# A low rank mix with tokens on partitions, the router's affine step on ScalarE, and relaid orders

## The chip, the core and the metric

The kernel runs on one core of a Trainium2 chip. The metric is the time of one execution in microseconds (us); the median of several runs stands for a kernel. Engines are named as in the profile: PE multiplies matrices, PEld loads its weights, DVE is VectorE, ACT is ScalarE, POOL is GpSimd, SP issues transfers.

## What is computed

Four batches of 512 tokens of width 512 go through four steps, each added to the running x. (1) A gated product in emulated int8 (each side scaled per column and per row, rounded, clipped): a layer norm of x against `fside` as gate and up weights, SiLU, and a second such product against the context `ctx`. (2) A router picks tokens and weighs a GELU feed-forward; here all tokens are picked, so each gets `sigmoid(score)` times its output. (3) A state space scan: the context is projected and convolved, and 16 states for each of 512 channels run over 512 tokens; the result is gated with SiLU of a layer norm of x. (4) A low rank mix of eight experts of rank 64:

```
h = relu(x @ W1 + b1);  alpha = softmax(h @ W2 + b2)          # 512 tokens x 8
vx = einsum("krd,bsd->bskr", V, x)                            # 512 tokens x 8 x 64
out = einsum("bsk,bskd->bsd", alpha, einsum("kdr,bskr->bskd", U, vx))
```

Scaling the 8 x 64 columns of `vx` by `alpha` and one product with U laid out as 512 x 512 gives the same.

## The kernel before, in words

Each engine has a list of stages, written out by hand in `ORDER` (L68 to L104), and walks it batch after batch (`walk`). A stage named in `LATE`, and the pieces of the scan from `SCAN_TAIL` = 53 on, belong to the batch before: an iteration does the end of batch b-1 and the start of batch b together. So there is a first half, three iterations and a last half. An engine runs its list strictly in order; `after(engine, counter, batch, n)` makes it wait for a semaphore that another engine (or itself) counts up.

The scan has 64 slots a batch, one for each state and 128 channels. For slot i ACT makes the decay (`decay`, L588, into two PSUM buffers), POOL the input product (`dbu`, L436, into a ring of eight), DVE the scan (L1163) and the product with C (`cmul`, L1157), POOL the sum into y (`add_up`, L461). POOL's piece i of `scan` issues the product of slot i+3 and then the sum of slot i-1. PE spreads rows of B and C over the partitions (`cast_b`, L791; L805); ACT copies B to SBUF. All other stages stand between scan pieces in the lists.

PE's other results go through four PSUM banks in two rings, one for early stages, one for late ones (`main_slot`, `released`): a stage waits until the one that had its bank was read.

The stages that the change and the prediction touch:
- **Quantization.** `cmax1`, `cmax2` reduce columns on DVE (L1180, L1260) to maxima of both sides; PE transposes them; `smooth1`, `smooth2` reduce again (L1189, L1193), floor, invert and multiply on a few columns (L1196 to L1200), POOL takes a root (`root`, L427), DVE floors (L1203) and inverts (L1205). `quant1`, `quant2` smooth both sides (L1216), take row maxima (L1218), make scales, and clip what ACT has rounded (L1229). PE then transposes; ACT copies. `cmax2` reduces the hidden activations and the context, `c_sb`.
- **Router.** `ln_f` on PE makes the score; ACT takes tanh (L674); DVE's `ln_f`, piece 2, makes `0.5 * tanh + 0.5` of 128x4 numbers (L1281), which `route` multiplies in (L1289). Gelu of the up products is `gelu0`, `gelu1` on ACT (L687), each in eight groups; a change between gelu and exp loads a table. `keep` (L521) scales the residual.
- **Mix.** PE transposes the normalized x (`xt_x`), ACT and DVE split it into high and low halves (L609, L1085), PE makes four hidden tiles (`hid`; three f16 products for one) and the logits (`mix`, L968), DVE the softmax. Then `mix_t` transposes the weights to 8 rows (PE, and ACT L650). For each of four tiles of rank columns `vx` spreads them to 128 rows with a matmul against `fan` (L983), ACT copies that (L661), and a split product gives V x with rank on partitions; `mixed` on DVE multiplies both (L1322). `out` needs all four tiles for every tile of tokens (L993); `add` adds to x.
- **Boundary.** ACT copies the transposed context (`ctx_t`, into `ctxT`, which shares memory with B's buffers), PE projects, DVE convolves, then `x_proj`, `dt_proj`, softplus (`soft`), the first quantization's maxima, and the late `gate_z`, `y_gate`, `y_add`, `ln_x`.
- **Weights.** In the first batch alone the weights are split into f16 halves: `weights` takes peaks on DVE (L1051, L1054), ACT scales (L494 to L498), POOL subtracts (L476).

## Time and profile before

| | |
|---|---|
| runs | 1173.35, 1174.12, 1179.70 us |
| median | 1174.12 us |
| profiled execution | 1179.79 us, span 1178.0 us |
| mean granted clock of PE | 0.849 |
| busy share of the span | PE 76%, DVE 74%, POOL 64%, ACT 56% |

The profile is of one execution. Its timeline lists instructions in order of time, with the idle time before each and who ended it; its groups add up the instructions of one line and shape; its windows give each engine's busy time in a stretch; its chain follows the waits back from the last instruction. Spans on POOL are rough, so its pace is better read from start to start.

### The profile page before, as it was taken

Reading aid. Unit: us, or ns where it says so; the run is one execution under the profiler, and the core shown is the slowest. Engines: PE = TensorE matmul, PEld = TensorE weight load, DVE = VectorE, ACT = ScalarE, POOL = GpSimd, SP = SyncE. Lnnn points to the kernel's source line nnn. Section 1 sums busy time; section 2 is a strip of 40 time slices with the busy share of each in tenths; the row PEclk is TensorE's granted clock in tenths of the full one; section 3 lists DMA queues with packets and bytes.
Section 4 is the critical chain, followed back from the end, with each engine's and each line's share of the span. In section 5 each row is a group of like instructions: output and inputs, shape, how many; then the busy total and the mean of one; then the engine's idle time right before and its main releaser. Section 6 shows DMA issues by size and latency. Waiting matters only on the chain.

```text
span 1178.0 us, 12058 instructions
## 1 busy us (share of the span) xinstructions
PE 890.8 (76%) x3972; PEld 497.3 (42%) x3972; DVE 870.4 (74%) x1062; ACT 661.6 (56%) x946; POOL 758.9 (64%) x671
## 2 busy tenths in 40 slices
PE   5521338788857889898858889797948889799388
PEld 2311227355334447364334447363334346364243
DVE  4777998786588898786578898777678898775401
ACT  2629257677727347667737347667636347764210
POOL 0258579998266479897365579896455679896100
PEclk9655658999887889898888899899878799899679
DMA  7302110000000006000100006000100004000000
GB/s 221 127 17 98 45 54 1 1 1 1 36 1 1 1 0 233 1 1 1 36 1 1 1 0 233 1 1 1 36 1 1 1 1 180 1 1 1 0 1 36
DMA packets 25640, 40.30 MB, mean 34 GB/s; under 512 B 7061, under 2 KB 9657, under 8 KB 25066
## 3 DMA queue, kind: packets, MB, share of 16 engines
q1 hardware_dynamic: 25578, 39.54, 9.8%
q8 instruction: 31, 0.51, 0.2%
q14 instruction: 31, 0.25, 0.1%
HBM read 35.34 MB, written 4.19 MB: 34 GB/s over the span
## 4 chain that ended last, share of the span: by engine, by line
POOL 33%; PE 24%; issue 18%; DVE 14%; ACT 9%; SPq 0%; DMA 0%; POOLq 0%; DVEq 0%; ACTq 0%
POOL y L461 13%; POOL ring L436 12%; PE main L755 9%; PE main L703 4%; PE main L940 3%; POOL delta L445 2%; POOL du L447 2%; DVE rm L1218 2%; POOL ring L443 2%; PE main L983 1%; PE main L785 1%; DVE ring L1163 1%; POOL w_hl L476 1%; PE main L968 1%; PE main L993 1%
## 5 line engine op out<-in xcount | busy, mean ns | idle before, releaser
L461 POOL TENSOR_TENSOR y<-y,ring 128x512 f32<-128x512 f32 x256 | 331.5, 1296 | 100.2 <-DVE ring L1157 99.9
L1163 DVE TENSOR_TENSOR_SCAN ring<-dA,ring 128x512 f32<-128x512 f32 x256 | 310.7, 1215 | 79.8 <-ACT dA L588 76.4
L436 POOL TENSOR_TENSOR ring<-du,Bs 128x512 f32<-128x512 f32 x256 | 329.7, 1290 | 5.5 <-ACT Bs L583 5.5
L588 ACT ACTIVATE dA<-delta,A_c 128x512 f32<-128x512 f32 x256 | 172.8, 686 | 149.1 <-DVE ring L1163 148.6
L940 PE MATMUL main<-late,fq 128*128 128x512 f32 x512 | 237.8, 621 | 6.9 <-ACT fq L687 6.9
L755 PE MATMUL main<-hb,w_hl 128*128 128x256 f16 x1536 | 183.0, 280 | 16.2 <-ACT fq L687 12.1
L1157 DVE TENSOR_TENSOR ring<-ring,bcC 128x512 f32<-128x512 f32 x256 | 169.2, 662 | 17.0 <-PE bcC L805 17.0
L755 PEld LDWEIGHTS main<-hb,w_hl 128*128 128x128 f16 x1536 | 152.2, 100 | 51.8 <-ACT fq L687 18.5
L940 PEld LDWEIGHTS main<-late,fq 128*128 128x128 f32 x512 | 102.8, 201 | 130.8 <-issue 117.4
L687 ACT ACTIVATE fq<-main,vecs,down_by 128x256 f32<-128x256 f32 x128 | 63.2, 562 | 8.4 <-PE main L755 7.9
L583 ACT ACTIVATE Bs<-bcB 128x512 f32<-128x512 f32 x64 | 37.1, 580 | 43.9 <-PE bcB L791 43.9
L588 ACT ACT_TABLE_LOAD x44 | 56.5, 1283 | 6.4 <-DVE up_by L1071 5.7
L805 PE MATMUL bcC<-bc,pick 96*128 96x512 bf16 x64 | 27.2, 424 | 42.9 <-DVE ring L1157 42.2
L993 PE MATMUL main<-UT,late 128*128 128x512 f32 x128 | 56.9, 594 | 3.2 <-DVE x L1327 3.2
L703 PE MATMUL main<-ident,xn 128*128 128x128 f32 x128 | 21.3, 316 | 49.2 <-DVE xn L1229 29.4
L755 PE MATMUL main<-late,V_hl 128*128 128x512 f16 x192 | 57.1, 461 | 1.8 <-DVE late L1322 1.8
L755 PE MATMUL main<-late,W_hl 128*128 128x512 f16 x192 | 50.9, 428 | 5.7 <-DVE late L1085 5.7
L687 ACT ACT_TABLE_LOAD x40 | 51.3, 1283 | 0.7
L1114 DVE SCALAR_TENSOR_TENSOR delta<-main,conv_c,delta 128x511 f32<-128x511 f32 (+2 forms) x48 | 35.6, 748 | 20.1 <-ACT delta L536 18.9
L771 PE MATMUL main<-Bs,in_T 128*128 128x512 f32 x64 | 38.6, 756 | 12.7 <-DVE delta L1114 9.7
L504 ACT ACTIVATE hb<-x,nmr_z,rs_z 128x512 f32<-128x512 f32 x16 | 12.1, 806 | 61.5 <-POOL nmr_z L419 61.4
L755 PEld LDWEIGHTS main<-late,V_hl 128*128 128x128 f16 x192 | 20.7, 115 | 47.9 <-issue 25.4
(220 smaller groups left out, 1288.8 us busy)
## 6 DMA issues: line engine op xcount, KB each, us to landing
late<-in_L_ffn_w_dram SPq DMA_DIRECT2D x5, 4096.0 KB, 13.9
x<-in_x_dram SPq DMA_DIRECT2D x4, 1024.0 KB, 6.3
fq<-in_fside_BxS2xS_dram SPq DMA_DIRECT2D x4, 1024.0 KB, 5.2
out_dram<-x SPq DMA_DIRECT2D x4, 1024.0 KB, 7.2
c_sb<-in_ctx_dram SPq DMA_DIRECT2D x4, 512.0 KB, 7.2
late<-in_L_ffn_V_dram SPq DMA_DIRECT2D x1, 1024.0 KB, 12.0
late<-in_L_ffn_U_dram SPq DMA_DIRECT2D x8, 128.0 KB, 5.5
y<-in_L_ffn_W_dram SPq DMA_DIRECT2D x1, 1024.0 KB, 5.9
```

The costliest lines, as they stand in the source:

```text
L436: nc.gpsimd.tensor_tensor(ring[:, i % RING, :], du[:, e, :], Bs[:, n % 2, :], ALU.mult).then_inc(sems["dbu"], 1)
L461: nc.gpsimd.tensor_tensor(y[:, e, :], y[:, e, :], ring[:, i % RING, :], ALU.add).then_inc(sems["ysum"], 1)
L583: nc.scalar.activation(Bs[:, n % 2, :], bcB[:], ACT.Copy).then_inc(sems["evB"], 1)
L588: nc.scalar.activation(dA[:, i % 2, :], delta[:, e, :], ACT.Exp, scale=A_c[:, e, n:n + 1]).then_inc(sems["exp"], 1)
L687: nc.scalar.activation(gT[:, f, :], src, ACT.Gelu_apprx_tanh, bias=b1_c[:, f:f + 1], scale=down_by[:, 0:1]).then_inc(sems[f"up{h}_a"], 1)
L703: return nc.tensor.transpose(dst, src, ident[0:src.shape[0], 0:src.shape[0]])
L755: m = nc.tensor.matmul(bank, left(a, k), right(c, k), start=(k == 0 and n == 0), stop=(k == DK - 1 and n == 2))
L771: m = nc.tensor.matmul(bank, in_T[:, k, e * P:(e + 1) * P], ctxT[:, k, :], start=(k == 0), stop=(k == CK - 1))
L940: m = nc.tensor.matmul(bank, gT[:, f, i * P:(i + 1) * P], w2_sb[:, f, :], start=False, stop=(f == FK - 1))
L993: m = nc.tensor.matmul(bank, xnd[:, j, i * P:(i + 1) * P], UT[:, j, :], start=(j == 0), stop=(j == T - 1))
L1157: nc.vector.tensor_tensor(r, r, bcC[:], ALU.mult).then_inc(sems["cmul"], 1)
L1163: nc.vector.tensor_tensor_scan(r, dA[:, i % 2, :], r, 0.0, ALU.mult, ALU.add).then_inc(sems["scan"], 1)
```

## The change

Parts: (a) the products with V now put tokens on partitions, so DVE multiplies by the weights as they lie; `mix_t`, `fan` and the copies of the spread weights go. The product is scaled, transposed by PE (`vt`, sixteen 128x128 transposes a batch), copied by ACT, and `out` takes one tile of tokens at a time. (b) `sig` is made by ACT right behind the tanh. (c) Small DVE instructions with one source get an odd number of columns (9, 5 or 3), the spare column set to one at the start. (d) The context's maxima come from `ctxT` at the boundary (`ctx_max`), with floor and reciprocal; `cmax2` and `smooth2` do the hidden side alone. (e) The lists of POOL, ACT, PE and DVE are laid out anew. SP's list does not change.

```diff
 def ln_f(b, when, piece):                                                  # ACT
...
+                    after(act, "ln_f_a", b, T + 1)
+                    nc.scalar.activation(sig[:], th4[:], ACT.Copy, bias=0.5, scale=0.5).then_inc(sems["ln_f_a"], 1)
...
 def scan_go(b, when, piece):                                               # ACT
...
+                after(act, "cx_v", b, 1)
...
+            def vt(b, when, j):
+                after(act, "vt_p", b, j + 1)
+                nc.scalar.activation(vxT[:, j, :], main[:, SLOT["vt", j], :], ACT.Copy).then_inc(sems["vt_a"], 1)
...
 def vx(b, when, j):                                                        # PE
-                if j == 0:
-                    after(pe, "mix_t_a", b, 1)
-                bank = main_slot("vx", 2 * j, b, pe, when)
-                nc.tensor.matmul(bank, fan[:, j * P:(j + 1) * P], mixT, start=True, stop=True).then_inc(sems["vx_p"], 1)
-                bank = main_slot("vx", 2 * j + 1, b, pe, when)
-                m = split_product(bank, lambda a, k: V_hl[:, a, k, j * P:(j + 1) * P], lambda c, k: x_hl[c][:, k, :])
+                bank = main_slot("vx", j, b, pe, when)
+                m = split_product(bank, lambda a, k: x_hl[a][:, k, j * P:(j + 1) * P], lambda c, k: V_hl[:, c, k, :])
                 m.then_inc(sems["vx_p"], 1)
+            def vt(b, when, j):
+                after(pe, "vx_v", b, j + 1)
+                bank = main_slot("vt", j, b, pe, when)
+                for c in range(T):
+                    m = turn(bank[:, c * P:(c + 1) * P], xnd[:, j, c * P:(c + 1) * P])
+                m.then_inc(sems["vt_p"], 1)
 def out_x(b, when, i):
+                after(pe, "vt_a", b, i + 1)
                 bank = main_slot("out", i, b, pe, when)
                 for j in range(T):
-                    if i == 0:
-                        after(pe, "vx_v", b, j + 1)
-                    m = nc.tensor.matmul(bank, xnd[:, j, i * P:(i + 1) * P], UT[:, j, :], start=(j == 0), stop=(j == T - 1))
+                    m = nc.tensor.matmul(bank, vxT[:, i, j * P:(j + 1) * P], UT[:, j, :], start=(j == 0), stop=(j == T - 1))
...
+            def ctx_max(b, when, piece):                                   # DVE
+                after(dve, "ctx_t_a", b, CK)
+                nc.vector.tensor_reduce(cmr[:, 0:CK], ctxT[:], AX_X, ALU.max, apply_absolute_value=True).then_inc(sems["cx_v"], 1)
+                after(dve, "cx_v", b, 1)
+                nc.vector.tensor_scalar(cmr[:], cmr[:], Q_EPS, None, ALU.max).then_inc(sems["cx_v"], 1)
+                after(dve, "cx_v", b, 2)
+                nc.vector.reciprocal(cmr[:, 0:CK], cmr[:, 0:CK]).then_inc(sems["cx_v"], 1)
...
-                    nc.vector.tensor_scalar(sv[:, nk:2 * nk], sq[:, 0:nk], Q_EPS, None, ALU.max).then_inc(sems[v], 1)
+                    nc.vector.tensor_scalar(sv[:, nk:2 * nk + 1], sq[:, 0:nk + 1], Q_EPS, None, ALU.max).then_inc(sems[v], 1)
...
 def mixed(b, when, j):
-                nc.vector.scalar_tensor_tensor(xnd[:, j, :], main[:, SLOT["vx", 2 * j + 1], :], down_by[:, 2:3], mix_bc[:, j % 2, :],
-                                               ALU.mult, ALU.mult).then_inc(sems["vx_v"], 1)
+                nc.vector.scalar_tensor_tensor(xnd[:, j, :].rearrange("p (k r) -> p k r", k=KX),
+                                               main[:, SLOT["vx", j], :].rearrange("p (k r) -> p k r", k=KX), down_by[:, 2:3],
+                                               al[:, j, :].unsqueeze(2).broadcast_to([P, KX, RX]), ALU.mult, ALU.mult).then_inc(sems["vx_v"], 1)
```

The lists, from where an iteration's boundary ends; what only repeats scan pieces is left out:

```diff
     "pool"
-        ("smooth1", 0, 1), ("ln_x", 0, 1), ("scan_go", 0, 1), ("scan", 0, 1), ("weights", 0, 1), ("scan", 1, 6),
-        ("smooth2", 0, 1), ("scan", 7, 10), ("ln_f", 0, 1), ("scan", 17, 36)),
+        ("smooth1", 0, 1), ("scan_go", 0, 1), ("scan", 0, 1), ("weights", 0, 1), ("ln_x", 0, 1), ("scan", 1, 7),
+        ("smooth2", 0, 1), ("scan", 8, 10), ("ln_f", 0, 1), ("scan", 18, 35)),
     "act"
-        ("gelu1", 0, 2), ("scan", 53, 2), ("gelu1", 2, 3), ("scan", 55, 2), ("gelu1", 5, 2), ("scan", 57, 2), ("gelu1", 7, 1), ("scan", 59, 3),
+        ("gelu1", 0, 2), ("scan", 53, 2), ("gelu1", 2, 2), ("scan", 55, 2), ("gelu1", 4, 2), ("scan", 57, 2), ("gelu1", 6, 1), ("scan", 59, 2), ("gelu1", 7, 1),
...
-        ("gelu0", 0, 2), ("scan", 26, 3), ("gelu0", 2, 1), ("scan", 29, 4), ("ln_f", 1, 1), ("scan", 33, 1), ("gelu0", 3, 2), ("scan", 34, 5),
-        ("gelu0", 5, 1), ("scan", 39, 1), ("gelu0", 6, 1), ("keep", 0, 1), ("scan", 40, 3), ("gelu0", 7, 1), ("scan", 43, 10)),
+        ("gelu0", 0, 1), ("scan", 25, 4), ("gelu0", 1, 3), ("scan", 29, 1), ("ln_f", 1, 1), ("scan", 30, 2), ("gelu0", 4, 2), ("scan", 32, 6),
+        ("keep", 0, 1), ("scan", 38, 2), ("gelu0", 6, 1), ("scan", 40, 1), ("gelu0", 7, 1), ("scan", 41, 6), ("scan", 63, 1), ("scan", 47, 6)),
     "pe"
-        ("xt_x", 0, 1), ("scan", 3, 1), ("hid", 0, 1), ("scan", 4, 1), ("scan", 62, 1), ("weights", 1, 2), ("hid", 1, 1), ("quant1", 0, 2), ("scan", 5, 1),
-        ("quant1", 2, 1), ("gateup", 0, 1), ("hid", 2, 1), ("scan", 6, 3), ("hid", 3, 1), ("scan", 63, 1), ("mix", 0, 1), ("cmax2", 0, 1),
-        ("scan", 9, 1), ("mix_t", 0, 1), ("vx", 0, 1), ("smooth2", 0, 1), ("vx", 1, 1), ("scan", 10, 2), ("vx", 2, 1), ("scan", 12, 2),
-        ("quant2", 0, 1), ("scan", 14, 1), ("vx", 3, 1), ("scan", 15, 1), ("quant2", 1, 1), ("scan", 16, 1), ("quant2", 2, 1),
-        ("down", 0, 1), ("scan", 17, 3), ("out", 0, 2), ("scan", 20, 1), ("out", 2, 1), ("ln_f", 0, 1), ("scan", 21, 2), ("out", 3, 1),
+        ("xt_x", 0, 1), ("hid", 0, 1), ("weights", 1, 1), ("hid", 1, 1), ("scan", 3, 1), ("weights", 2, 1), ("hid", 2, 1), ("scan", 4, 1), ("quant1", 0, 1),
+        ("scan", 5, 1), ("quant1", 1, 1), ("scan", 6, 1), ("quant1", 2, 1), ("scan", 7, 2), ("gateup", 0, 1), ("hid", 3, 1), ("scan", 9, 1), ("mix", 0, 1),
+        ("scan", 10, 1), ("vx", 0, 1), ("cmax2", 0, 1), ("vx", 1, 1), ("smooth2", 0, 1), ("scan", 11, 1), ("vt", 0, 1), ("vx", 2, 1), ("out", 0, 1),
+        ("vt", 1, 1), ("vx", 3, 1), ("scan", 12, 4), ("quant2", 0, 1), ("scan", 16, 1), ("out", 1, 1), ("quant2", 1, 2), ("scan", 17, 1), ("down", 0, 1),
+        ("scan", 62, 1), ("scan", 18, 1), ("vt", 2, 1), ("scan", 19, 1), ("vt", 3, 1), ("out", 2, 1), ("scan", 20, 1), ("out", 3, 1), ("scan", 21, 2),
     "dve"
-        ("ln_x", 0, 1), ("quant1", 0, 3), ("xt_x", 0, 1), ("scan", 0, 2), ("quant1", 3, 1), ("scan", 2, 2), ("quant1", 4, 1), ("scan", 4, 3),
-        ("gateup", 0, 1), ("scan", 7, 1), ("silu", 0, 1), ("cmax2", 0, 1), ("scan", 8, 1), ("mix", 0, 1), ("smooth2", 0, 1), ("scan", 9, 2),
...
-        ("scan", 16, 1), ("down", 0, 1), ("ln_f", 0, 1), ("scan", 17, 1), ("add", 0, 1),
+        ("ln_x", 0, 1), ("quant1", 0, 1), ("scan", 0, 1), ("xt_x", 0, 1), ("quant1", 1, 2), ("scan", 1, 2), ("quant1", 3, 1), ("scan", 3, 2), ("quant1", 4, 1),
+        ("scan", 5, 3), ("gateup", 0, 1), ("scan", 8, 2), ("silu", 0, 1), ("mix", 0, 1), ("cmax2", 0, 1), ("mixed", 0, 1), ("smooth2", 0, 1), ("scan", 10, 1),
...
+        ("add", 0, 1), ("scan", 12, 1), ("quant2", 3, 1), ("scan", 13, 2), ("quant2", 4, 1), ("scan", 15, 2), ("mixed", 3, 1), ("scan", 17, 1),
+        ("add", 1, 1), ("down", 0, 1), ("ln_f", 0, 1), ("scan", 18, 3), ("add", 2, 1),
```

At the boundary DVE's list puts `ctx_max` behind `scan_end`, `y_gate` behind `ln_q` instead of ahead of `x_proj`, and both `cmax1` ahead of `route1`; of the weights, piece 1 (the two peaks) goes from ahead of `cmax1` to behind it.

## Rows read from the trace of the kernel before

**Rows 1.** The page: the chain that ended last, by engine.
```profile
POOL 33%; PE 24%; issue 18%; DVE 14%; ACT 9%; SPq 0%; DMA 0%; POOLq 0%; DVEq 0%; ACTq 0%
```

**Rows 2.** Timeline, POOL behind the second layer norm: start, length, instruction, idle before.
```profile
738.79 1.26 POOL L436 TENSOR_TENSOR ring<-du,Bs 128x512 f32<-128x512 f32 x1
...
741.24 1.25 POOL L436 TENSOR_TENSOR ring<-du,Bs 128x512 f32<-128x512 f32 x1
744.31 1.26 POOL L461 TENSOR_TENSOR y<-y,ring 128x512 f32<-128x512 f32 x1 [1.81 <-DVE ring L1157]
...
761.72 1.26 POOL L461 TENSOR_TENSOR y<-y,ring 128x512 f32<-128x512 f32 x1 [2.65 <-DVE ring L1157]
```

**Rows 3.** Timeline, DVE in the same stretch.
```profile
735.73 6.79 DVE L1281 TENSOR_SCALAR sig<-th 128x4 f32<-128x4 f32 x1
742.44 1.21 DVE L1163 TENSOR_TENSOR_SCAN ring<-dA,ring 128x512 f32<-128x512 f32 x1
...
744.15 1.21 DVE L1163 TENSOR_TENSOR_SCAN ring<-dA,ring 128x512 f32<-128x512 f32 x1
...
759.84 1.22 DVE L1163 TENSOR_TENSOR_SCAN ring<-dA,ring 128x512 f32<-128x512 f32 x1 [5.87 <-ACT dA L588]
```

**Rows 4.** Windows: length, PE, PEld, DVE, ACT, POOL busy; clock, DMA.
```profile
611.20:694.90 83.70, 66.81 (x279) 34.18 (x280) 74.74 (x93) 45.24 (x78) 49.68 (x41) 0.82 0.00 1
808.70:873.40 64.70, 50.04 (x126) 22.83 (x125) 42.78 (x64) 29.82 (x38) 26.81 (x31) 0.84 0.05 16
1079.10:1178.00 98.90, 72.42 (x236) 34.82 (x234) 20.66 (x38) 14.44 (x21) 3.12 (x9) 0.81 0.03 11
```

**Rows 5.** Groups by line, ACT: shapes, count, busy us, mean ns.
```profile
L687 ACT ACT_TABLE_LOAD x40 | 51.3, 1283 | 0.7
...
L674 ACT ACTIVATE th<-main,rb_c,down_by 128x4 f32<-128x4 f32 x4 | 1.3, 336 | 0.0
```

**Rows 6.** Groups by line, DVE: the terms of the sum.
```profile
L1322 DVE SCALAR_TENSOR_TENSOR late<-main,down_by,late 128x512 f32<-128x512 f32 x16 | 12.0, 747 | 27.1 <-PE main L755 27.1
...
L1260 DVE TENSOR_REDUCE fq<-c_sb 128x256 f32<-128x1024 f32 x4 | 7.6, 1901 | 0.0
...
L1218 DVE TENSOR_REDUCE rm<-hb 128x4 f32<-128x1024 f32 x4 | 4.9, 1220 | 0.1
...
L1193 DVE TENSOR_REDUCE mx<-main 128x4 f32<-128x512 f32 x4 | 2.7, 684 | 0.0
...
L1051 DVE TENSOR_REDUCE peak<-x 128x1 f32<-128x2048 f32 x1 | 2.3, 2275 | 0.0
```

**Rows 7.** Groups by line, DVE: small one-source instructions of several widths.
```profile
L1203 DVE TENSOR_SCALAR sv<-sq 128x2 f32<-128x2 f32 x4 | 4.9, 1225 | 3.3 <-POOL sq L427 3.3
...
L1071 DVE TENSOR_SCALAR up_by<-up_by 128x4 f32<-128x4 f32 x1 | 0.2, 170 | 0.0
...
L1069 DVE TENSOR_SCALAR down_by<-peak 128x1 f32<-128x1 f32 x1 | 0.1, 145 | 0.0
L1068 DVE TENSOR_SCALAR down_by<-peak 128x3 f32<-128x3 f32 x1 | 0.1, 138 | 0.0
```

**Rows 8.** Timeline, PE at the end of the last batch.
```profile
1131.75 5.60 PE L968 MATMUL main<-W_sb,late 128*128 128x8 f32 x32 [0.87 <-ACT late L613]
...
1142.70 4.85 PE L755 MATMUL main<-late,V_hl 128*128 128x512 f16 x12
...
1148.54 2.76 PE L755 MATMUL main<-late,V_hl 128*128 128x512 f16 x12
...
1158.63 13.90 PE L993 MATMUL main<-UT,late 128*128 128x512 f32 x32
```

**Rows 9.** One line, L1229: a wide clip, ns min/median/max.
```profile
L1229 DVE TENSOR_SCALAR fq<-fq x4: 1339/1344/2053, 114.7 to 894.1; 128x2048 f32<-128x2048 f32 x4
```

**Rows 10.** Timeline, DVE at a batch boundary.
```profile
567.99 1.23 DVE L1121 TENSOR_TENSOR y<-y,hb 128x1024 f32<-128x1024 f32 x1 [2.07 <-POOL y L461]
...
579.07 2.29 DVE L1150 SCALAR_TENSOR_TENSOR du<-ring 128x2048 f32<-128x2048 f32 x1 [3.96 <-ACT ring L565]
```

More of the change, by code:

```diff
@@ new lines @@
+    "dve": pieces(("scan", 53, 3), ("gate_z", 0, 1), ("scan", 56, 7), ("in_proj", 0, 1), ("scan", 63, 1), ("scan_end", 0, 1),
+        ("ctx_max", 0, 1), ("x_proj", 0, 1), ("ln_q", 0, 1), ("weights", 0, 1), ("y_gate", 0, 1), ("soft", 0, 1), ("cmax1", 0, 2),
+        ("route1", 0, 1), ("weights", 1, 1), ("route1", 1, 1), ("gate_z", 1, 1), ("smooth1", 0, 1), ("weights", 2, 1),
+        ("y_gate", 1, 1), ("y_add", 0, 1), ("weights", 3, 3), ("ln_x", 0, 1), ("quant1", 0, 1), ("scan", 0, 1), ("xt_x", 0, 1),
+        ("quant1", 1, 2), ("scan", 1, 2), ("quant1", 3, 1), ("scan", 3, 2), ("quant1", 4, 1), ("scan", 5, 3), ("gateup", 0, 1),
+        ("scan", 8, 2), ("silu", 0, 1), ("mix", 0, 1), ("cmax2", 0, 1), ("mixed", 0, 1), ("smooth2", 0, 1), ("scan", 10, 1),
+        ("mixed", 1, 1), ("quant2", 0, 1), ("scan", 11, 1), ("quant2", 1, 1), ("mixed", 2, 1), ("quant2", 2, 1), ("add", 0, 1),
+        ("scan", 12, 1), ("quant2", 3, 1), ("scan", 13, 2), ("quant2", 4, 1), ("scan", 15, 2), ("mixed", 3, 1), ("scan", 17, 1),
+        ("add", 1, 1), ("down", 0, 1), ("ln_f", 0, 1), ("scan", 18, 3), ("add", 2, 1), ("scan", 21, 1), ("ln_f", 1, 1),
+        ("scan", 22, 3), ("add", 3, 1), ("scan", 25, 24), ("route0", 0, 1), ("scan", 49, 1), ("route0", 1, 1), ("scan", 50, 3)),
@@ L106 @@
 }
-LATE = {"up1", "gelu1", "dn1", "route1", "gate_z", "y_gate", "y_add", "ln_x", "xt_x", "hid", "relu", "mix", "mix_t", "vx", "mixed", "out", "add",
+LATE = {"up1", "gelu1", "dn1", "route1", "gate_z", "y_gate", "y_add", "ln_x", "xt_x", "hid", "relu", "mix", "vx", "vt", "mixed", "out", "add",
         "store", "scan_end", "norm_x"}
@@ L119 @@
 TAKES = {"ctx_t": [CK], "in_proj": [1] * T, "x_proj": [1], "y_add": [T], "dt_proj": [T], "cmax1": [1, 1], "xt_x": [T], "smooth1": [2], "hid": [1] * DK,
-         "quant1": [DK, DK, 1], "mix": [1], "gateup": [T], "mix_t": [1], "cmax2": [1], "vx": [2] * T, "smooth2": [1], "out": [1] * T,
+         "quant1": [DK, DK, 1], "mix": [1], "gateup": [T], "cmax2": [1], "vx": [1] * T, "vt": [1] * T, "smooth2": [1], "out": [1] * T,
          "quant2": [CK, CK, 1], "down": [T], "ln_f": [T, 1], "up0": [1] * GROUPS, "up1": [1] * GROUPS, "dn0": [1, 1, 0, 0], "dn1": [1, 1, 0, 0]}
@@ L188, in build @@
         dt_T = sb("dt_T", [2 * NS + DR, DM])
-        fan = dt_T[0:KX, :]
         b2_rows = sb("b2_rows", [96, DM], BF16)
@@ L853, in cmax2 @@
             def cmax2(b, when, piece):
-                after(pe, "cmax2_v", b, 2)
+                after(pe, "cmax2_v", b, 1)
                 bank = main_slot("cmax2", 0, b, pe, when)
-                for a in range(2):
-                    for k in range(CK):
-                        m = turn(bank[:, (a * CK + k) * P:(a * CK + k + 1) * P], cm2[:, a, k * P:(k + 1) * P])
+                for k in range(CK):
+                    m = turn(bank[:, k * P:(k + 1) * P], cm2[:, k * P:(k + 1) * P])
                 m.then_inc(sems["cmax2_p"], 1)
@@ L1333, in _ @@
                       "quant2": quant("quant2", "smooth2", hb[:, :, 0:DC], c_sb[:], sc2, CK),
[L1334 removed]
+                      "gateup": gateup, "silu": silu, "cmax2": cmax2, "ctx_max": ctx_max, "down": down, "ln_f": ln_f, "route0": route(0), "route1": route(1),
                       "ln_x": ln_x, "mix": mix, "mixed": mixed, "add": add, "scan": scan, "scan_end": scan_end}
```

162 lines of the change are left out of this document (73 added, 89 removed).

## The prediction

> **What bounds the kernel now.** I read the chain of waits first: POOL leads with 33%, then PE with 24% [rows 1]. The timeline of the long stretch behind the second layer norm shows why: POOL starts a slot of the scan (one product, one sum) every 2.45 us, without a gap but for two, and in both it waits for DVE, 1.81 us and 2.65 us [rows 2]. DVE needs 1.71 us a slot there [rows 3]. So POOL is the bound of this stretch, and DVE has time over. The windows show the three other kinds of stretch [rows 4]. Between the two layer norms DVE is busy 74.7 of 83.7 us and POOL 49.7, so DVE and what it waits for is the bound. Across the batch boundary no engine is busy more than 50.0 of 64.7 us: a serial chain. At the end DVE has 20.7 of 98.9 us and PE 72.4: PE's order is the bound.
>
> The sum is made against the profiled execution of 1179.8 us, of which 1178.0 are its span. The median of the three runs, 1174.1, is 0.5% below it; I take the saving off the median. About 0.5% (6 us) is also what a measurement of this kernel can tell from no change.
>
> **The router's affine step.** DVE does it on 128x4 numbers in one instruction of 6.79 us: it starts at 735.73, while POOL runs without a gap, and ends at 742.52 [rows 3], just as POOL's last released instruction ends (741.24 and some 1.25) and POOL has nothing left [rows 2]. So it waited until POOL ran dry, and POOL then idles 1.81 us until DVE has scanned again. The Trainium skill (SBUF — State Buffer, Who interferes with whom) says that of a DVE instruction on both ports and a POOL instruction the later one is blocked until the other has finished; by one instruction's wait (1.3 us here) this step would cost POOL nothing, and the saving would be 16 us smaller. The trace shows five in a row, so I go by the trace.
>
> The second gap comes 17 us later: ScalarE runs gelu groups and the scaled residual with few decays between them, and DVE waits 5.87 us for a decay [rows 3]. A stall of 6.79 us costs POOL 1.81 when DVE starts with its full lead, so one of 5.87 would cost about 0.9 then; behind the router step the lead is spent, and it costs 2.65. Both gaps stand in all four batches. Moved to ScalarE, the step is one more instruction like the tanh ahead of it, 336 ns [rows 5], under a scan that waits for POOL; without that cover it would cost 4 x 0.3. The route step's new wait, for ScalarE's counter, ended long before. I count 4.0 of the 4.46 us, as the relaid gelu groups may keep some: 4 x 4.0 = **16 us**; bounds 4 x 1.8 = 7 and 4 x 4.46 = 18.
>
> **Between the layer norms.** DVE loses per batch: the context's maxima, 1.90 us [rows 6]; part of the reduction behind cmax2, which halves and takes 0.68 now [rows 6], so between 0 and 0.34, I take 0.25; one reciprocal, as small as the 0.17 of its kind [rows 7]; and the wait of the small maximum in smooth2, 1.23 us where the unhindered kind takes 0.17 [rows 7], if its odd width frees it. For that I look at three one-off rows: three columns take 138 ns, one column 145, four columns 170 [rows 7]. Three go like one, not like four, so I take odd widths not to wait: 1.06 saved. No row has an odd width beside a busy POOL, so the bounds are 0 and 1.06. Sum 3.4. In its place the lists put one more slot (1.71) and two residual additions (under the 0.75 of a mixing step [rows 6]) ahead of the second layer norm: 3.1. So DVE's work there stays, and POOL has one slot (2.45) less behind it.
>
> What can change is DVE's idle time, 83.7 - 74.7 = 9 us. Each mixed tile used to wait for a fan matmul, its copy on ScalarE and a product; now the products need no weights, DVE reads the weights along the columns (the same 512 columns, one operand spread: I keep 0.75; a spread operand could cost nothing or as much again), and a token tile's transposes and final products start by themselves. DVE's idle before the mixing steps is 27.1 us in all [rows 6]. Some 18 of it lie in the tail: a tile there comes every 3.74 us and its step takes 0.75, so 3.0 three times, and up to 10.2 between the logits' end and the first product's [rows 8]. That leaves 8 to 9 us for three batches, up to 3 a batch to win. Against it PE now does three hidden products, not two, ahead of the quantization's transposes, and the split of x stands ahead of the second smoothing on DVE: up to two products of 2.76 [rows 8] to lose, if DVE has nothing in between; it has scan pieces. The wide clips may meet a busier POOL, 2.05 instead of 1.34 us [rows 9]. I take 1.0 won: 3 x (2.45 + 1.0) = **10.5 us**, bounds a batch -3 and +5.5.
>
> In the first batch there is no late work: DVE's 3.4 less and 1.7 more leave 1.7, with the slot 4.2. But two of the weights' peak reductions (2.28 us each [rows 6]) move from idle time to behind the column maxima, just ahead of the wide one that lets ScalarE split the weights. Part is covered, as POOL's softplus holds the next step anyway; I take 1.2 of 0 to 4.6. **3 us**.
>
> **The boundary.** The context's maxima come here: a reduction over 1,024 columns, 1.22 us [rows 6], and two small ones of 0.17, ahead of what waits for them on DVE. But DVE waits 2.07 us for POOL at that place, and the gating product that waited moves into the 3.96 us that DVE waits for ScalarE ahead of softplus [rows 10]. So 1.6 us cost nothing; uncovered they would cost 3 x 1.6 = 5. On POOL the scan's first products pass ahead of a layer norm whose statistics come later. The second half's gelu goes from four groups to five (a pair of table loads, 2.57 us [rows 5]), the first half's from six to five: level in sum, but the later one lies near the path, bound +2.6 a batch. SP's queue does not change.
>
> **The tail.** In the last batch PE ends the logits at 1137.35; 5.35 us later the first product starts, behind softmax, transposes, a copy and a fan; then a tile every 3.74 (fan and product), and 13.90 us of final products until 1172.5 [rows 8]. Now the first two products follow the logits at once, over the softmax. PE's work from there: four products of 2.76, sixteen transposes (four tiles at about the 1.0 us between softmax and fan in the old order), 13.9 of final products: 11.0 + 4.0 + 13.9 = 28.9, so until 1166.3: **6 us** less. Bounds: the first product, behind its wait, took 4.85 [rows 8], so up to 2 more; four copies on ScalarE uncovered, up to 2.5 less.
>
> **Sum.** 16 + 10.5 + 3 + 6 = 35.5; 1174.1 - 35.5 = **1138.6 us**.
>
> **Rivals.** (1) New waits eat the middle: the hidden products on PE, ahead of the quantization, delay DVE. For it: DVE's 9 us of idle hang on PE and ScalarE already. Against it: one slot more is done anyway. It leaves 16 + 6: 1152. (2) Odd widths wait like even ones; the 138 ns were one row, beside an idle POOL. Then 1.06 us a batch stay, on the engine that bounds: 1138.6 + 4.2 = 1143. The Trainium skill (Advanced Engine Details and Errata, 2x-2p Requirements) has this rule: an outermost count that is odd, over one and equal in source and destination takes the two-port mode like an even one. (3) POOL's gaps stay: ScalarE's gelu groups turn out to set the pace, 4.5 us turn up elsewhere in the stretch, and the middle gives nothing. Against it: a full lead covers some 5 us [rows 2, 3]. It leaves the tail: 1168. (4) Slower: the wide clips, four a batch, fall where POOL runs without a gap and wait as the router step did, 6.8 instead of 1.5 us, in the stretch that DVE bounds. It decides from eight of the sixteen on, 8 x 5.3 = 42; with all, 1138.6 + 85 = 1223. Against it: clips met a busy POOL before and took 2.05 at most [rows 9], and POOL is short of work there [rows 4].
>
> **Numbers.** Forecast 0.45, (1) 0.18, (2) 0.25, (3) 0.06, (4) 0.06. Forecast, (1), (2) and a third of (3) are faster by over 0.5% (under 1168.2): 0.90; the rest of (3) and a little of (4) are within it: 0.05; slower 0.05. The range: below, the bounds of the parts 18 + 17 + 4 + 8 = 47 give 1127, and I allow 10 more, since DVE's remaining idle time may shrink with it; above, the middle lost and half of the steady gain: 1160. So 1116 to 1160.
>
> **What would show it.** Right: no small DVE instruction of 6.8 us; POOL's long stretch without the gaps of 1.81 and 2.65; one slot more done at the second layer norm; the small maximum of smooth2 at 0.15 us; the last product some 29 us behind the logits. Wrong: a POOL gap of some us behind a gelu group; over 10 us of DVE idle between the layer norms; clips over 3 us.

## The result and the profile after

The changed kernel takes 1158.82 us (median of 4 runs, 1157.38 to 1161.15) against 1173.9 for the kernel before: ratio 0.986, interval 0.9836 to 0.9884. That is 15.1 us of the 35.5 forecast. The kernel before took 1173.1 to 1174.1 us in four of its 66 runs, three of them among these four, and 1176.9 to 1180.4 us in all others, for a reason that stays open; against runs of that length, in the experiments below, the changed kernel stands at 0.9823 (0.9807 to 0.9839), some 21 us. Traces are compared with traces (spans 1178.0 and 1155.6, 22.4 us apart); the median of the kernel before is 5.8 us below its profiled run, that of the changed kernel 1.4 above.

Windows of the changed kernel over the same three stretches as [rows 4] (length; busy time of PE, PEld, DVE, ACT, POOL; clock, DMA):

```profile
603.45:688.89 85.44, 67.17 (x294) 37.07 (x295) 73.89 (x93) 40.55 (x70) 47.06 (x39) 0.86 0.00 0
798.00:862.70 64.70, 50.73 (x128) 23.21 (x126) 44.40 (x66) 35.55 (x45) 31.77 (x33) 0.84 0.05 17
1062.00:1155.60 93.60, 68.32 (x241) 35.17 (x239) 20.68 (x38) 13.84 (x20) 3.13 (x9) 0.83 0.03 11
```

Between the layer norms DVE has as much to do as before (73.89 to 74.74), but the stretch is 1.7 us longer, with one scan slot more done in it: DVE idles 11.6 us, not 9. The tail is 5.3 us shorter.

POOL in the long stretch (behind the second layer norm, where it runs almost without a gap), to be read against [rows 2]: the gaps of 1.81 and 2.65 us are gone, two small ones have come.

```profile
702.55 1.26 POOL L464 TENSOR_TENSOR y<-y,ring 128x512 f32<-128x512 f32 x1 [0.47 <-DVE ring L1147]
...
720.49 1.26 POOL L464 TENSOR_TENSOR y<-y,ring 128x512 f32<-128x512 f32 x1 [0.70 <-DVE ring L1147]
```

The same stretch on DVE and on ScalarE. No step of 6.79 us is left as in [rows 3]; the affine step is the second line of ScalarE, 0.20 us. But DVE waits 3.72 us for PE's broadcast of C, and ScalarE has run three of gelu's eight groups in one go (2.84 us between two table loads). On PE an up product stands ahead of that broadcast, and it waited for ScalarE's gelu itself (third fence):

```profile
719.72 0.69 DVE L1147 TENSOR_TENSOR ring<-ring,bcC 128x512 f32<-128x512 f32 x1 [3.72 <-PE bcC L805]
```

```profile
714.61 2.84 ACT L687 ACTIVATE fq<-main,vecs,down_by 128x256 f32<-128x256 f32 x6
...
719.76 0.20 ACT L675 ACTIVATE sig<-th 128x4 f32<-128x4 f32 x1
```

```profile
716.60 2.79 PE L755 MATMUL main<-hb,w_hl 128*128 128x256 f16 x24 [1.90 <-ACT fq L687]
719.23 0.38 PE L805 MATMUL bcC<-bc,pick 96*128 96x512 bf16 x1
```

DVE's groups (count, busy us, mean ns, idle ahead of them), to be read against [rows 6, 7]. The mixing step still takes 0.75 us and waits 15.3 us in all, not 27.1; the small maximum at three columns still takes 1.22 us:

```profile
L1325 DVE SCALAR_TENSOR_TENSOR late<-main,down_by,al 128x512 f32<-128x512 f32 x16 | 11.9, 746 | 15.3 <-PE main L755 15.3
...
L1230 DVE TENSOR_SCALAR sc<-rm 128x9 f32<-128x9 f32 x8 | 5.1, 634 | 0.2
...
L1210 DVE TENSOR_SCALAR sv<-sq 128x3 f32<-128x3 f32 x4 | 4.9, 1225 | 3.3 <-POOL sq L430 3.3
...
L1165 DVE TENSOR_SCALAR cmr<-cmr 128x3 f32<-128x3 f32 x4 | 2.7, 667 | 0.1
```

DVE's waits, as total us, times, longest, for the one wait that grew most: in the kernel before, then in the changed one.

```profile
DVE ring L1157 <- PE bcC L805: 17.0, 16, 1.7
```

```profile
DVE ring L1147 <- PE bcC L805: 43.7, 23, 3.7
```

PE at the end of the last batch, against [rows 8]: the logits end at 1121.0, the products with V follow at once, the last product ends at 1150.1. The first line is the four hidden tiles ahead of the logits.

```profile
1101.38 13.23 PE L755 MATMUL main<-late,W_hl 128*128 128x512 f16 x48 [1.42 <-DVE late L1075]
...
1115.48 5.53 PE L967 MATMUL main<-W_sb,late 128*128 128x8 f32 x32 [0.87 <-ACT late L617]
1120.87 6.85 PE L755 MATMUL main<-V_hl,late 128*128 128x512 f16 x24
...
1143.07 7.03 PE L987 MATMUL main<-UT,late 128*128 128x512 f32 x16
```

DVE at a batch boundary, against [rows 10]: the gating product no longer waits for POOL here and now stands just ahead of DVE's wait for ScalarE, as forecast; that wait is 4.41 us.

```profile
565.64 1.19 DVE L1111 TENSOR_TENSOR y<-y,hb 128x1024 f32<-128x1024 f32 x1
571.24 2.29 DVE L1140 SCALAR_TENSOR_TENSOR du<-ring 128x2048 f32<-128x2048 f32 x1 [4.41 <-ACT ring L568]
```

The stretches, from the ends of POOL's sums in the timelines: a batch's first sum, the 18th (the second layer norm is over), the 53rd, the last. For each, the lengths in us batch by batch; the last column is an experiment told below, the changed code under the lists of before (span 1137.1).

| stretch | before | changed kernel | changed code, old lists |
|---|---|---|---|
| start to the first batch's 18th sum | 178.2 | 175.7 | 175.6 |
| first to 18th sum | 72.1, 72.2, 72.6 | 70.8, 71.2, 68.7 | 68.0, 70.2, 68.0 |
| 18th to 53rd sum | 90.4 (four times) | 88.1, 87.0, 87.1, 86.9 | 85.9, 85.9, 85.8, 85.9 |
| 53rd to the next batch's first (or the last) sum | 98.6, 100.1, 99.6, 24.2 | 99.6, 101.1, 100.8, 25.1 | 99.0, 99.7, 99.1, 23.8 |
| last sum to the end | 98.9 | 93.6 | 90.4 |

As savings, in that order: forecast 3 + 10.5 + 16 + 0 + 6 = 35.5; changed kernel 2.5 + 6.2 + 12.5 - 4.1 + 5.3 = 22.4; changed code under the old lists 2.6 + 10.7 + 18.1 + 0.9 + 8.5 = 40.8.

### The profile page after: what moved, and what is told of

The parts are those of the page before. It is cut to its first block and busy times, and to the rows that moved or that the text cites. A ratio compares the mean times of both kernels' runs of the same rounds, so it can differ in the third digit from the quotient of the medians.

```text
span 1155.6 us, 12085 instructions
## 1 busy us (share of the span) xinstructions
PE 864.5 (75%) x3980; PEld 502.5 (43%) x3980; DVE 844.3 (73%) x1061; ACT 661.0 (57%) x946; POOL 762.4 (66%) x675
## 5 line engine op out<-in xcount | busy, mean ns | idle before, releaser
L1153 DVE TENSOR_TENSOR_SCAN ring<-dA,ring 128x512 f32<-128x512 f32 x256 | 311.4, 1217 | 68.0 <-ACT dA L591 55.9
L939 PE MATMUL main<-late,fq 128*128 128x512 f32 x512 | 229.1, 604 | 0.0
L755 PE MATMUL main<-hb,w_hl 128*128 128x256 f16 x1536 | 187.2, 284 | 30.6 <-ACT fq L687 24.9
L755 PEld LDWEIGHTS main<-hb,w_hl 128*128 128x128 f16 x1536 | 154.5, 102 | 63.2 <-ACT fq L687 28.9
L939 PEld LDWEIGHTS main<-late,fq 128*128 128x128 f32 x512 | 99.6, 195 | 116.6 <-issue 114.4
L703 PE MATMUL main<-ident,xn 128*128 128x128 f32 x128 | 28.6, 397 | 45.9 <-DVE xn L1236 33.7
L755 PE MATMUL main<-V_hl,late 128*128 128x512 f16 x192 | 51.7, 428 | 3.7 <-DVE late L1325 2.8
L586 ACT ACTIVATE Bs<-bcB 128x512 f32<-128x512 f32 x64 | 37.4, 584 | 21.2 <-PE bcB L791 18.4
L703 PE MATMUL main<-ident,late 128*128 128x128 f32 x128 | 24.6, 346 | 31.1 <-ACT late L516 25.4
```

The costliest lines, as they stand in the source:

```text
L586: nc.scalar.activation(Bs[:, n % 2, :], bcB[:], ACT.Copy).then_inc(sems["evB"], 1)
L703: return nc.tensor.transpose(dst, src, ident[0:src.shape[0], 0:src.shape[0]])
L755: m = nc.tensor.matmul(bank, left(a, k), right(c, k), start=(k == 0 and n == 0), stop=(k == DK - 1 and n == 2))
L939: m = nc.tensor.matmul(bank, gT[:, f, i * P:(i + 1) * P], w2_sb[:, f, :], start=False, stop=(f == FK - 1))
L1153: nc.vector.tensor_tensor_scan(r, dA[:, i % 2, :], r, 0.0, ALU.mult, ALU.add).then_inc(sems["scan"], 1)
```

## The experiments

Ratios are to the kernel before on the same chip; its median in these runs lay between 1178.7 and 1179.2 us. Edits are shortened to the calls, operands or parts of lists that change.

**Two repeats.**

> The kernel before, unchanged, as a second look. Its profiled execution took 1179.8 us where its other runs took 1173.4 to 1174.1. Theory A (that execution is a long one of several): this profile spans 1171 to 1174 us, and the 5 to 7 us less lie in stretches where PE sets the end (boundary, middle, tail), with POOL's gaps of 1.81 and 2.65 us there as before. Theory B (the profiling lengthens this kernel): it spans about 1178 us again.

Span 1178.0, median 1179.6, ratio 1.0002: theory A fell. Theory B's span came out, but not its reason, as the nine runs beside the profiled one are as long (1177.4 to 1180.1 us).

> The changed kernel, unchanged, on a chip that is shared with runs of the kernel before. Theory A (the saving is the affine step's alone, and the new mix, the lists and the rest come out even): the ratio to before is 0.982 to 0.985, as for the kernel before with that step alone. Theory B (the rest adds what the forecast said, some 19 us): 0.967 or less on such a chip. Theory C (the rest costs): 0.988 or more.

0.9823 (0.9807 to 0.9839), 1159.6 us: theory A by the number. That the rest comes out even is true of its sum alone: below, the code is worth some 20 us more than the step, and the lists cost as much.

**The affine step alone, and put back.** The kernel before, with

```
-  nc.vector.tensor_scalar(sig, th4, 0.5, 0.5, mult, add)
+  nc.scalar.activation(sig, th4, Copy, bias=0.5, scale=0.5)
```

> The kernel before with one part of the change alone: the router's affine step on ScalarE, everything else and all orders as before. Theory A (the DVE step that waits for POOL makes both gaps): POOL's gap of 1.81 us is gone in all four batches, that of 2.65 falls to 0.9 or less, 3.4 to 4 us a batch, 1158 to 1161 us against 1174 (ratio 0.987 to 0.989). Theory B (ScalarE's gelu groups and decays set the pace there): the gap of 2.65 us stays or grows to about 4.5, and the time stays within 1174 +- 4.

0.9834 (0.9816 to 0.9851), 1158.8 us: theory A, and more than it said. POOL's groups in the long stretch (86 us of it) show no idle time at all:

```profile
L461 POOL TENSOR_TENSOR y<-y,ring 128x512 f32<-128x512 f32 x36 | 46.4, 1290 | 0.0
```

All of the 4.46 us a batch came back, and the kernel is as fast as with the whole change. What it gained beyond these 18 us is in part TensorE's clock: in the tail (2.3 us shorter) PE made the logits in 3.74 us at a granted clock of 1.00, where the kernel before took 5.60 at 0.64. The opposite test put the step back on DVE in the changed kernel, in this place of its list:

```
-  ("scan", 25, 24)
+  ("scan", 25, 11), ("ln_f", 2, 1), ("scan", 36, 13)
```

> The changed kernel with one part undone: the router's affine step back on DVE, behind scan slot 35, the rest as changed. Theory A: 12 to 14 us of the 15 come back, 1170 to 1174 us. Theory B (the relaid gelu groups closed the gaps, not the step): under 5 us come back, 1159 to 1164 us.

0.9834 (0.9813 to 0.9854), 1157.7 us: theory B by its number, but not for its reason. Nothing came back because the step took 0.83 us here, so this run says nothing of the gelu groups. (Its line: ns min/median/max.)

```profile
L1285 DVE TENSOR_SCALAR sig<-th x4: 825/838/857, 215.2 to 987.4; 128x4 f32<-128x4 f32 x4
```

Two slots later in DVE's list:

```
+  ("scan", 25, 13), ("ln_f", 2, 1), ("scan", 38, 11)
```

> The changed kernel with the affine step back on DVE, two scan slots later than in the earlier run (there it took 0.83 us, and POOL's product waited at that moment for ScalarE's copy of B). Theory A (the step waits until POOL first has an instruction that is not released): here the next copy of B is early, so it waits 4 us or more, until POOL waits for B or for DVE, in each batch. Theory B (it waits for the one POOL instruction that runs): 1.3 us or less, as in the earlier run.

```profile
L1285 DVE TENSOR_SCALAR sig<-th x4: 6008/6010/6018, 219.3 to 998.3; 128x4 f32<-128x4 f32 x4
```

Theory A: 6.01 us in all four batches, 1166.2 us (one run). POOL beside it: the step starts at 738.73, POOL's last released instruction ends at 744.71, the step at 744.74, and POOL then waits 1.81 us, as in the kernel before.

```profile
743.42 1.29 POOL L439 TENSOR_TENSOR ring<-du,Bs 128x512 f32<-128x512 f32 x1
746.52 1.27 POOL L464 TENSOR_TENSOR y<-y,ring 128x512 f32<-128x512 f32 x1 [1.81 <-DVE ring L1145]
```

In the run with the step two slots earlier, ScalarE's copy of B landed at 730.28 and POOL's product that needs it started at 730.30: POOL had an unreleased instruction for an instant, and the step ended at 730.42. In the other three batches the copy landed as closely (0.03 to 0.05 us) ahead of the product. So what the step costs hangs on where it stands.

That a small DVE instruction always waits until POOL has an unreleased one is not shown. The small maximum of the second smoothing, in the changed kernel, waited for one product of POOL alone. The sum behind that product needed a slot which DVE had finished by 644.2, and it followed without a gap:

```profile
655.80 1.22 DVE L1210 TENSOR_SCALAR sv<-sq 128x3 f32<-128x3 f32 x1 [0.82 <-POOL sq L430]
```

```profile
655.74 1.26 POOL L439 TENSOR_TENSOR ring<-du,Bs 128x512 f32<-128x512 f32 x1
656.96 1.26 POOL L464 TENSOR_TENSOR y<-y,ring 128x512 f32<-128x512 f32 x1
```

**The small columns.** Even widths again:

```
-  tensor_scalar(sv[:, nk:2*nk+1], sq[:, 0:nk+1], Q_EPS, None, max)
+  tensor_scalar(sv[:, nk:2*nk], sq[:, 0:nk], Q_EPS, None, max)
```

> The changed kernel with the even widths of before (8, 4 and 2 columns in place of 9, 5 and 3), the rest as changed. Theory A (an odd width waits for POOL like an even one): the small maximum of the second smoothing takes 1.22 us as with three columns, the scales of the first batch behind POOL's weight split take about 3 us as with nine, and the time stays within 2 us of the changed kernel's 1159. Theory B (odd widths free some of these instructions in the changed kernel's order, and other causes made the waits): single waits grow or appear, 2 to 6 us slower. Theory C (odd widths wait more): the waits of nine, five and three columns at 0.6 to 3.2 us go, 2 to 5 us faster.

0.9822 (0.9808 to 0.9835), 1158.0 us, and the waits that the expectation names are as with odd widths: theory A.

```profile
L1230 DVE TENSOR_SCALAR sc<-rm 128x8 f32<-128x8 f32 x8 | 5.1, 635 | 0.2
...
L1210 DVE TENSOR_SCALAR sv<-sq 128x2 f32<-128x2 f32 x4 | 4.9, 1224 | 3.3 <-POOL sq L430 3.3
```

Then two-source forms, with constant columns (the scales as a maximum and a product in one):

```
+  tensor_tensor(sv[:, nk:2*nk], sq[:, 0:nk], eps_c[:, 0:nk], max)
+  scalar_tensor_tensor(sc, rm, Q_EPS, inv_c, max, mult)
```

> The changed kernel with the small columns at even widths and their limits taken from constant columns (one-source instructions become two-source ones: maximum with a column, maximum and product with a column). Theory A (the one-source form waits for POOL, whatever the width): the small maximum of the second smoothing falls from 1.22 to about 0.2 us in each batch, the scales of the first batch from 3.15 to about 0.2, the context's from 0.83 to 0.2, and the kernel gains 4 to 8 us on the changed kernel's 1158. Theory B (any small DVE instruction waits beside a busy POOL): the times of these instructions and the whole stay, within 2 us.

0.9827 (0.9813 to 0.984): theory A fell, these wait as long (1217 ns). Then a reduction over pairs, where the odd places of sq hold the constant (the context's limit likewise, the scales as in the changed kernel):

```
+  tensor_reduce(sv[:, nk:2*nk], sq[:, 0:nk, :], AX_X, max)
```

> The changed kernel with the limits of two small columns (second and first smoothing, context) taken by a reduction over pairs (value, constant) in place of the odd-width maximum. Theory A (a reduction does not wait for POOL, and the 1.06 us that the forecast counted lies on the path of the stretch between the layer norms): the small maximum of the second smoothing takes 0.2 us in place of 1.22, the context's 0.2 in place of 0.83, and the kernel is 3 to 5 us faster than the changed kernel's 1159. Theory B (it does not wait, but the time is taken up by what is late next): 0.2 us, and within 2 us of 1159. Theory C (any small DVE instruction that reads SBUF waits): 1.22 and 0.83 us as before.

```profile
L1231 DVE TENSOR_SCALAR sc<-rm 128x9 f32<-128x9 f32 x8 | 8.2, 1022 | 0.2
...
L1211 DVE TENSOR_REDUCE sv<-sq 128x2 f32<-128x4 f32 x4 | 0.6, 156 | 3.3 <-POOL sq L431 3.3
```

Theory B: 156 ns in place of 1225, and 0.9817 (0.9804 to 0.9831), 1157.7 us. The wait went on to the next small instruction, the scales: 1.28 us in the second quantization, where the changed kernel had 0.20.

**The middle's order.** On PE, and on DVE (the expectation's "first hidden product" is the first product with V, `vx` 0; the hidden tiles are `hid`):

```
-  ("scan", 9, 1), ("mix", 0, 1), ("scan", 10, 1), ("vx", 0, 1), ("cmax2", 0, 1)
+  ("scan", 9, 1), ("vx", 0, 1), ("mix", 0, 1), ("scan", 10, 1), ("cmax2", 0, 1)
-  ("silu", 0, 1), ("mix", 0, 1), ("cmax2", 0, 1)
+  ("silu", 0, 1), ("cmax2", 0, 1), ("mix", 0, 1)
```

> The changed kernel with one place reordered: PE does the first hidden product ahead of the logits (not between them and the transposes of the gated maxima), and DVE reduces the gated maxima ahead of the softmax. Theory A (that product, 5.1 us there at half the clock, holds back DVE's 2.06 us in front of the first mixing step and the second smoothing behind it): the stretch between the layer norms is 2 to 3 us shorter in each of three batches, 6 to 9 us less than the changed kernel. Theory B (the wait only moves, to the logits or the second product): within 2 us. Theory C: the logits come 2.76 us later and DVE with them, up to 8 us slower.

0.9799 (0.9786 to 0.9813), 1155.6 us: between A and B. That product in the changed kernel, at a granted clock of 0.53:

```profile
648.18 5.10 PE L755 MATMUL main<-V_hl,late 128*128 128x512 f16 x12
```

POOL's wait ahead of the second smoothing's root, in the changed kernel and here (profiled at the same batch):

```profile
655.06 0.71 POOL L430 TENSOR_TENSOR sq<-rt,half_c 128x2 f32<-128x2 f32 x1 [16.01 <-DVE rt L1206]
```

```profile
651.98 0.71 POOL L430 TENSOR_TENSOR sq<-rt,half_c 128x2 f32<-128x2 f32 x1 [12.99 <-DVE rt L1206]
```

The place is shown (3.0 us shorter); a part is lost again by the next one, as PE's second product with V then ran at a granted clock of 0.53 (5.09 us for 12 matmuls, 2.75 at full clock).

**The boundary's gelu groups.** The expectation counts as one group what ScalarE does between two table loads. On ScalarE:

```
-  ("gelu1", 6, 1), ("scan", 59, 2), ("gelu1", 7, 1), ("scan", 61, 1)
+  ("gelu1", 6, 2), ("scan", 59, 3)
```

> The changed kernel with the fourth and the fifth gelu group of the second half together again, so one pair of ScalarE's table loads fewer ahead of the context's projection. Theory A (the fifth group delays the boundary, 1 to 2.5 us in each of three): 3 to 6 us less than the changed kernel. Theory B (DVE's and PE's work there hides it): within 2 us.

0.9772 (0.9755 to 0.9788), 1153.2 us: theory A by its size, but not only for its reason. POOL's wait over the projection, between two sums, fell from 14.3 to 14.8 us to 11.7 to 11.8, and PE shows where. The context's projection in the changed kernel, then here:

```profile
540.13 3.70 PE L771 MATMUL main<-Bs,in_T 128*128 128x512 f32 x8 [0.47 <-ACT Bs L531]
546.56 5.40 PE L771 MATMUL main<-Bs,in_T 128*128 128x512 f32 x8 [2.73 <-DVE delta L1104]
```

```profile
534.95 3.60 PE L771 MATMUL main<-Bs,in_T 128*128 128x512 f32 x8
540.29 1.98 PE L771 MATMUL main<-Bs,in_T 128*128 128x512 f32 x4 [1.75 <-DVE delta L1104]
542.51 1.98 PE L771 MATMUL main<-Bs,in_T 128*128 128x512 f32 x4 [0.24 <-DVE delta L1104]
```

The second pair of products comes after a shorter wait (1.75 us, not 2.73), and it took twice 1.98 us in place of 5.40. The granted clock over 546.6 to 549.0 was 0.60 in the first, and 1.00 over both products in the second. That the shorter wait kept the clock up is not shown: with the affine step on DVE two slots later, the second pair came after the same 2.73 us in all three boundaries and took twice 1.98 us in each.

```profile
550.17 1.98 PE L769 MATMUL main<-Bs,in_T 128*128 128x512 f32 x4 [2.73 <-DVE delta L1102]
552.40 1.98 PE L769 MATMUL main<-Bs,in_T 128*128 128x512 f32 x4 [0.24 <-DVE delta L1102]
```

Then this edit, the order of the middle and the two-source forms together:

> The changed kernel with the two-source forms, the first hidden product ahead of the logits, and the gelu groups together: the three repairs at once. Theory A (they lie in different stretches and add): 3 + 6 us and what the two-source forms give, about 1145 us (ratio 0.970 to 0.973). Theory B (a wait behind each takes part of it back): 1150 or more.

0.9778 (0.9765 to 0.9792), 1152.3 us: theory B. The projection's second half took 5.40 us again in the second batch, and POOL's wait over it was 14.2 us in two of three boundaries; the middle's gain went there.

And the gelu groups with the reductions:

> The changed kernel with the gelu groups of the second half together and the reductions in place of the small maxima: the fastest version so far with the repair of the wait. Theory A (they add): 1148 to 1151 us. Theory B (the clock that TensorE is granted at the context's projection moves with every shift of the order and takes it back): 1152 to 1156, with the wait at scan slot 62 at 14 us in some batches and 11.7 in others.

0.9744 (0.973 to 0.9757), 1149.1 us, with the wait of 11.7 to 11.8 us in all three boundaries: within A.

**The lists.** The changed code, under the lists of before, with the transposes and their copies set behind their products (here ScalarE's part; PE's likewise, and ctx_max behind scan_end on DVE):

```
-  ("mix_t", 0, 1), ..., ("vx", 0, 1), ("scan", 10, 1), ("vx", 1, 1), ("round2", 0, 1), ("scan", 11, 1), ("vx", 2, 1), ("scan", 12, 1)
+  ("scan", 9, 2), ("round2", 0, 1), ("scan", 11, 1), ("vt", 0, 1), ("scan", 12, 1), ("vt", 1, 1)
```

> The changed code under the lists of before (the new transposes put behind their products, the context's maxima behind the last scan slot; affine step on ScalarE). It tells what the relaid lists give and what the code gives: the kernel before with the affine step alone is at 1157 to 1159 (ratio 0.9834), the changed kernel at 1157 to 1160 (0.9823). Theory A (the new code is worth what the forecast said, and the new lists lose it): 1140 to 1148. Theory B (the code itself gains little): 1154 to 1160. Theory C (the code needs the new lists): over 1160.

0.9817 (0.9804 to 0.9831), 1156.9 us, theory B's number, but with a stall of its own: the last copy (vt 3) stood behind three decays, and DVE waited 3.89 us behind it. So it decided nothing between the theories; one copy in the wrong place can cost what the whole order costs. With that copy moved up:

```
-  ("vt", 2, 1), ("scan", 16, 3), ("vt", 3, 1)
+  ("vt", 2, 2), ("scan", 16, 3)
```

> The changed code under the lists of before once more, with the last two copies of the transposed products on ScalarE put directly behind one another: in the earlier run the last copy stood behind three decays, and DVE waited 3.89 us for ScalarE's copy of the layer norm's rounding, 4 to 5.5 us a batch at scan slot 20. Theory A (the new mix is worth what the forecast said, 10 to 15 us over the affine step's saving, and the lists lost it): 1138 to 1148. Theory B (the new code gives little under either lists): 1152 to 1159.

0.9662 (0.9649 to 0.9675), 1139.0 us: theory A. The same code under the relaid lists takes 20 us more. DVE's wait for the broadcast of C stays as in the kernel before, and POOL's wait ahead of the root is 13.09 us, not 16.01:

```profile
DVE ring L1145 <- PE bcC L803: 19.7, 22, 2.0
```

```profile
640.35 0.71 POOL L428 TENSOR_TENSOR sq<-rt,half_c 128x2 f32<-128x2 f32 x1 [13.09 <-DVE rt L1204]
```

Next the relaid lists between the projection and the second layer norm alone, those of before elsewhere:

```
-  ("scan", 21, 4), ("gelu0", 0, 1), ("scan", 25, 4), ("gelu0", 1, 3), ("scan", 29, 1), ("ln_f", 1, 1)
+  ("scan", 22, 4), ("gelu0", 0, 2), ("scan", 26, 3), ("gelu0", 2, 1), ("scan", 29, 4), ("ln_f", 1, 1)
```

> The changed code with the relaid lists from the context's projection to the second layer norm, and the lists of before elsewhere: the gelu groups of both halves, their products, and the route steps. Under the lists of before throughout, the same code takes 1139 us; under the relaid ones 1158 to 1159.6. Stage by stage the two traces differ by 5 us in the long stretch, 6.7 at the boundaries, 4.6 between the layer norms, 3.3 in the tail. Theory A (each stretch pays for its own lists): 10 to 12 us come back, 1146 to 1149. Theory B (the middle's order sets what DVE and TensorE's clock meet later): 1153 or more.

0.9712 (0.9699 to 0.9725), 1145.4 us, theory A and a little more: 13 to 14 of the 20 us come back with the gelu groups, up products and route steps in their old order, some 6 stay with the order between projection and second layer norm. Not all that came back is order. Against the changed kernel this trace is 5.4 us shorter at the boundaries, 3.6 in the long stretch and 5.1 in the tail, and in the tail both have the same lists. There PE made the same hidden tiles and logits, behind nearly the same waits, at granted clocks of 1.00 and 1.00 here, 0.79 and 0.65 in the changed kernel, and 0.87 and 1.00 (12.10 and 3.74 us) under the lists of before:

```profile
1094.25 10.53 PE L753 MATMUL main<-late,W_hl 128*128 128x512 f16 x48 [1.47 <-DVE late L1073]
1105.65 3.74 PE L965 MATMUL main<-W_sb,late 128*128 128x8 f32 x32 [0.87 <-ACT late L615]
```

The old lists with the reductions, then also with the last gelu groups together (`("gelu1", 5, 3), ("scan", 57, 5)` on ScalarE):

> The changed code under the lists of before (1139 us), with the reductions over pairs in place of the odd-width maxima. Theory A (in these lists the 1.06 us of the second smoothing lie on DVE's path): 3 to 5 us faster, 1134 to 1136. Theory B (the wait passes to the next small instruction, as in the run on the relaid lists): within 2 us of 1139.

0.9654 (0.9641 to 0.9667), 1138.3 us, theory B: the freed wait is worth nothing measurable under these lists either (the scales take 1.25 us in its place).

> The same with the last two gelu groups of the second half together, so three groups and one pair of table loads fewer. Theory A (as with the relaid lists, the wait at scan slot 62 falls from 13.9 to 11.7 us when the context's second pair of products runs at the full clock): 4 to 7 us faster than without it. Theory B (the longer last group delays DVE's decays and the projection by as much): within 2 us, or slower.

0.9789 (0.9776 to 0.9803), 1154.1 us, slower by 16: theory B. The same merger that helped above costs here: from the 57th to the 58th sum POOL takes 6.1 to 6.9 us a batch, 2.5 to 3.1 without it, and that is where ScalarE runs three pieces of gelu in one go. PE's second pair ran at full clock (twice 1.98 us), but the first took 6.54, after 2.32 us of idling.

## Why the prediction was wrong

**The step that failed is the price of the relaid lists.** The forecast took new code and new order as one and found the order's price in the rows of before: "level in sum" for the gelu groups at the boundary, 0.46 of the gaps kept in the long stretch, "1.0 won" of DVE's idle time in the middle. The code was worth what the sum says, and more, under the lists of before: 40.8 us against 35.5, of which 2.9 are a higher granted clock in the tail. The relaid order took back 18.4 of them, in every stretch but the start (table); in the tail it is those 2.9 us of the clock, on the same matmuls, and not a later place in a list. What is late in the middle and in the long stretch is PE. In the middle its list puts the first product with V ahead of the maxima's transposes, and that product took 5.10 us where 2.75 is its time at full clock. In the long stretch it puts up products ahead of the broadcast of C; the one shown took 2.79 us at full clock, after waiting 1.90 for ScalarE's gelu. Of the 20.4 us that are missing from the forecast, 13.1 lie in the traces, the 18.4 less the 5.3 that the code gave above the sum; the other 7.3 are, to a rounding, the medians against the profiled runs (5.8 and 1.4).

**Router's affine step**: mechanism right, size right by itself. Counted 16; alone it gave all 4.46 us a batch (18). In the changed kernel 12.5, as the relaid lists put three gelu groups in a row and DVE waits 3.72 us for PE. The second gap did follow from the first: it went with it, whole. The Trainium skill (SBUF — State Buffer, Who interferes with whom) says that the later of the two is blocked until the other instruction has finished; one instruction's wait would be 1.3 us. The small maximum agrees (1.22 us, one product of POOL), the affine step does not, and the measurement decides: 6.79 and 6.01 us, through five of POOL's instructions or more, where its next ones were released, and 0.83 where one was not. So the step's price was read rightly from its own row, but which waits last longer than one instruction stays open.

**Between the layer norms**: 6.2 of 10.5 (three times 3.45 is 10.35). The slot more was done (2.45 a batch), but the idle time grew by 2.6 us where I counted 1.0 less. The first product with V stands between the logits and the maxima's transposes; moved away, POOL's wait is 3.0 us shorter. The prediction had seen hidden products ahead of the first quantization as a rival, but not this product ahead of the second. The 10.7 under the old lists agree in size, not in working: no slot more was done there, and DVE had less to do, so that agreement is luck.

**Odd widths**: the 1.06 us a batch were wrong, on a row with an idle POOL. Rival (2) was right that odd widths wait, 1.22 us at two columns and at three; the rule of the Trainium skill (Advanced Engine Details and Errata, 2x-2p Requirements) agrees. Its price was wrong too: free of the wait, the time stays, as the next small instruction waits instead. The two-source form waits as well (1.22 us), the reduction does not (0.156 us). The Trainium skill (SBUF — State Buffer, Who interferes with whom) says both: two inputs in SBUF contend with GpSimd's reads, reductions never do on this chip.

**First batch**: 2.5 of 3, right in size in this trace (1.5 in that of the repeat). **Boundary**: 0 forecast, 4.1 lost. The maxima cost nothing on the path, as said: under the old lists they stand there too, and the boundary is 0.9 us shorter than before. The relaid gelu groups do cost: with the last two put together it is some 7.7 us shorter than in the changed kernel, part of it the clock in the projection's second pair. That clock is no new loss, as the pair took 5.40 us under the old lists too and 5.12 to 6.76 in the kernel before. The bound of 2.6 a batch held the loss. **Tail**: 5.3 of 6. From the end of the logits to the last product PE takes 29.1 us (28.9 worked out), and the kernel ends 6 us earlier after the logits than before; the logits themselves come 0.7 us later. At equal clocks (0.87 in the hidden tiles, 1.00 in the logits) the part is worth 6.2: the tail takes 96.6 us in the kernel before with the affine step moved, and 90.4 with the changed code under the old lists.

**The other rivals**: (1) came true in part, with the price above. (3) did not: POOL's gaps went. (4) did not: the clips took 0.69 to 2.13 us.

## What to carry over

Where a change brings new code and a new hand-written order, time the new code under the old order too, and price the order engine by engine: which queue now has a long item ahead of a short one that another engine waits for. The fastest version here is the changed code under the old lists, 1138.3 to 1139.0 us. Before some us are put down to an order, compare the granted clock over the same matmuls in both traces. Freeing a small DVE instruction from its wait beside POOL pays only when the instruction behind it does not wait in its place, and a DVE step of 0.2 us is best put where POOL is about to wait anyway, or on another engine.
